# Causal attention: three banks for shifted scores, one for weighted values

### What is the reference?

```python
scores = jnp.einsum('bhqd,bhkd->bhqk', q, k) * scale
causal = jnp.triu(jnp.ones((s, s), dtype=bool), k=1)
scores = jnp.where(causal[None, None], -jnp.inf, scores)
attn = jax.nn.softmax(scores, axis=-1)
out = jnp.einsum('bhqk,bhkd->bhqd', attn, v)
```

### Which lines change?

The shifted scores go round a ring of three banks, and both halves share one bank for the weighted values. The counts that start with credits follow. `keep_out` of the half before stands after the second head of the second key tile, where it stood after the fourth.

```diff
--- before.py
+++ after.py
@@ -496,7 +496,8 @@
         s2_ready, p_ready, pv_done, o_copied, oT_ready, o_step = (sem(n) for n in ("s2", "pr", "pv", "oc", "ot", "os"))
         nm_step, max_kept = sem("nq"), sem("mk")
         pool_past = sem("pp")
-        BANK_S1, BANK_S2, BANK_PV, BANK_T = 0, SCORES, SCORES + 2, SCORES + 4
+        RING = 3
+        BANK_S1, BANK_S2, BANK_PV, BANK_T = 0, SCORES, SCORES + RING, SCORES + RING + 1
         later = lambda it: not isinstance(it, int) or it > 0
 
         def iterations(engine, body):
@@ -629,7 +630,7 @@
                 def shifted_score(it, side, c, kt, h, u):
 
                     pe.wait_ge(p_ready, it * NU + u + 1)
-                    bank = BANK_S2 + u % 2
+                    bank = BANK_S2 + u % RING
                     q0 = max(c * CH, kt * P)
                     n = (c + 1) * CH - q0
                     diag = q0 == kt * P
@@ -642,20 +643,20 @@
 
                 def weigh(it, side, c, kt):
 
-                    pe.wait_ge(p_ready, it * NU + BASE[c] + (kt + 1) * G0 + 2)
+                    pe.wait_ge(p_ready, it * NU + BASE[c] + (kt + 1) * G0 + RING)
                     if kt == 0:
                         if c == 0:
                             pe.wait_ge(v_ready, it + 1)
                         pe.wait_ge(o_copied, 2 * it + c + 1)
                     lo = max(0, kt * P - c * CH)
                     for h in range(G0):
-                        last = nc.tensor.matmul(ps[32 * h:32 * h + 32, BANK_PV + c, lo:CH], values[side][:, kt, h, :],
+                        last = nc.tensor.matmul(ps[32 * h:32 * h + 32, BANK_PV, lo:CH], values[side][:, kt, h, :],
                                                 probs[pv_of(c, kt) % 3][:, h, lo:CH], start=(kt == 0),
                                                 stop=(kt == KT[c] - 1))
                     last.then_inc(pv_done, 1)
 
                 def turn_out(it, c):
-                    pe.wait_ge(o_copied, 2 * it + 3 + c)
+                    pe.wait_ge(o_copied, 2 * it + 2 + c)
                     for j in range(TPC):
                         t = c * TPC + j
                         last = nc.tensor.transpose(ps[:, BANK_T, j * P:(j + 1) * P], oT[:, t * P:(t + 1) * P],
@@ -721,14 +722,14 @@
             @block.scalar
             def _(act):
                 nc.scalar.preload_act_table_set("exp_and_others")
-                act.sem_inc(p_ready, 2)
-                act.sem_inc(o_copied, 2)
+                act.sem_inc(p_ready, RING)
+                act.sem_inc(o_copied, 1)
                 act.sem_inc(oT_ready, 2)
 
                 def keep_out(it, c):
                     act.wait_ge(pv_done, NPV * it + pv_of(c, KT[c]))
                     act.wait_ge(oT_ready, 2 * it + c + 1)
-                    nc.scalar.activation(oT[:, c * CH:(c + 1) * CH], ps[:, BANK_PV + c, :],
+                    nc.scalar.activation(oT[:, c * CH:(c + 1) * CH], ps[:, BANK_PV, :],
                                          ACT.Copy).then_inc(o_copied, 1)
 
                 def keep_max(it, c):
@@ -750,7 +751,7 @@
                             lo = max(0, kt * P - c * CH)
                             for h in range(G0):
                                 act.wait_ge(s2_ready, it * NU + u + 1)
-                                nc.scalar.activation(probs[pv_of(c, kt) % 3][:, h, lo:CH], ps[:, BANK_S2 + u % 2, 0:CH - lo],
+                                nc.scalar.activation(probs[pv_of(c, kt) % 3][:, h, lo:CH], ps[:, BANK_S2 + u % RING, 0:CH - lo],
                                                      ACT.Exp, scale=HD0 ** -0.5).then_inc(p_ready, 1)
                                 u += 1
                                 if kt == 1 and h == 0:
@@ -758,10 +759,11 @@
                                         keep_max(it, 1)
                                     elif follow:
                                         keep_max(it + 1, 0)
-                            if kt == 1 and c:
-                                keep_out(it, 0)
-                            elif kt == 1 and later(it):
-                                keep_out(it - 1, 1)
+                                if kt == 1 and h == 1:
+                                    if c:
+                                        keep_out(it, 0)
+                                    elif later(it):
+                                        keep_out(it - 1, 1)
 
                 iterations(act, body)
                 keep_out(NIT - 1, 1)
```

### What does the profiler show before the change?

How to read it: one execution, slowest core, us unless ns; L and a number is a source line. 1 busy time by engine, 2 the same in 40 slices (tenths; PEclk the granted TensorE clock), 3 DMA queues, 4 the chain that set the end, 5 groups by cost and what they waited for, 6 DMA issues and landing times. The chain is left out here.

```text
span 2826.3 us, 45571 instructions
## 1 busy us (share of the span) xinstructions
PE 2342.5 (83%) x14122; PEld 1155.5 (41%) x14170; DVE 1932.1 (68%) x2984; ACT 1334.3 (47%) x2845; POOL 966.8 (34%) x791
## 2 busy tenths in 40 slices
PE   6499999998489999968577777766999887999877
PEld 3134444443333333323123232323666543666643
DVE  6777777773544444458898889876888634888833
ACT  3256666666232222225554545534666523666622
POOL 3411111110200000023666666645666323666511
PEclk9799999999689999989799999987999998999999
DMA  4400000000000000000000000010111100111101
GB/s 142 96 13 27 26 23 23 23 26 4 12 0 0 0 0 0 0 0 1 0 1 0 1 0 0 0 59 18 31 28 31 24 0 5 31 28 32 28 4 30
DMA packets 45029, 54.17 MB, mean 19 GB/s; under 512 B 8400, under 2 KB 36048, under 8 KB 44496
## 3 DMA queue, kind: packets, MB, share of 16 engines
q1 hardware_dynamic: 44880, 52.26, 6.8%
HBM read 25.63 MB, written 9.44 MB: 12 GB/s over the span
## 5 line engine op out<-in xcount | busy, mean ns | idle before, releaser
L786 DVE TENSOR_REDUCE at_pm<-ps 128x1 f32<-128x512 f32 (+3 forms) x768 | 391.8, 553 | 126.2 <-PE ps L617 79.9
L753 ACT ACTIVATE at_p<-ps 128x512 f32<-128x512 f32 (+3 forms) x768 | 350.2, 488 | 193.3 <-PE ps L639 145.8
L1493 POOL TENSOR_TENSOR sc_seen<-hT 128x1024 f32<-128x1024 f32 x128 | 301.0, 2352 | 186.6 <-DVE hT L1549 150.6
L1549 DVE TENSOR_TENSOR_SCAN hT<-sc_decay,ps 128x1024 f32<-128x1024 f32 x128 | 292.6, 2286 | 19.3 <-ACT sc_decay L1457 13.5
L1394 PE MATMUL ps<-sc_seen,ident 128*128 128x512 f32 x512 | 263.6, 639 | 36.7 <-POOL sc_seen L1493 26.9
L617 PE MATMUL ps<-at_k,at_q 125*128 125x512 bf16 (+3 forms) x768 | 252.1, 331 | 42.9 <-DMA at_k<-qk_parts 34.6
L1103 ACT ACTIVATE mi_gate<-ps,w_odd 128x512 f32<-128x512 f32 (+1 forms) x136 | 93.4, 687 | 331.5 <-PE ps L1062 315.3
L636 PE MATMUL ps<-at_q,at_k 128*128 128x512 bf16 (+3 forms) x720 | 234.6, 327 | 17.3 <-ACT at_p L753 6.9
L1462 ACT ACTIVATE hT<-ps 128x1024 f32<-128x1024 f32 x128 | 131.0, 1023 | 221.3 <-POOL sc_seen L1493 128.7
L1870 ACT ACTIVATE la_p<-ps,la_nm 128x128 f32<-128x128 f32 x512 | 182.0, 381 | 112.8 <-DVE la_nm L1928 112.8
L1120 DVE SCALAR_TENSOR_TENSOR mi_up<-ps,w_odd,mi_gate 128x512 f32<-128x512 f32 x128 | 96.1, 751 | 183.5 <-ACT mi_gate L1103 183.5
(11 more groups left out here) (287 smaller groups left out, 4880.1 us busy)
## 6 DMA issues: line engine op xcount, KB each, us to landing
la_vs<-la_v SPq DMA_DIRECT2D x128, 128.0 KB, 2.3
qk_parts<-pj_piece SPq DMA_DIRECT2D x56, 128.0 KB, 2.4
w_odd<-in_w_l1f SPq DMA_DIRECT2D x1, 4361.0 KB, 13.4
at_k<-qk_parts SPq DMA_DIRECT2D x32, 128.0 KB
w_odd<-in_w_l0f SPq DMA_DIRECT2D x1, 3313.5 KB, 15.8
at_q<-qk_parts SPq DMA_DIRECT2D x32, 96.0 KB
resid<-in_x SPq DMA_DIRECT2D x4, 512.0 KB, 7.4
at_q<-qk_parts SPq DMA_DIRECT2D x32, 64.0 KB
```

What stands on the lines that cost most here:

```text
L753: nc.scalar.activation(probs[pv_of(c, kt) % 3][:, h, lo:CH], ps[:, BANK_S2 + u % 2, 0:CH - lo], ACT.Exp, scale=HD0 ** -0.5).then_inc(p_rea ...
L786: nc.vector.tensor_reduce(part_max[side][:, c, h * TPC + qt % TPC, k0 // CH:k0 // CH + 1], ps[:, BANK_S1 + u % SCORES, 0:n], axis=AX.X, op ...
L1493: nc.gpsimd.tensor_tensor(seen[n % 2][:, :], state[n % 2], c_rows[n % 2], ALU.mult).then_inc(weighed, 1)
L1549: nc.vector.tensor_tensor_scan(state[n % 2], decay[n % 2][:, :], flat(BANK_PUSH), 0.0, ALU.mult, ALU.add).then_inc(scanned, 1)
```

### How long did it take before?

| what | value |
|---|---|
| median of 3 runs (lowest to highest) | 2825.13 us (2823.86 to 2831.29) |
| the profiled execution's own time | 2828.16 us |
| its span in the profile | 2826.3 us |
| TensorE matmul busy, whole span | 2342.5 us (83%) |
| VectorE busy, whole span | 1932.1 us (68%) |
| ScalarE busy, whole span | 1334.3 us (47%) |
| row maxima (VectorE, L786), 768 times | 391.8 us |
| exponentials (ScalarE, L753), 768 times | 350.2 us |
| shifted scores (TensorE, L636), first to last start | 150.2 to 695.5 us |

### What did the forecast say?

No single bound in the attention stage: TensorE and ScalarE hand two banks to and fro. 67 us gained, less 24 for the output bank and 5 for VectorE, is 38 us less: 2787 us, range 2762 to 2812.

### What happened to the run time?

The edit saved 1.0% of the run time.

The changed kernel takes 2798.61 us (median of 4 runs, 2795.08 to 2799.42) against 2824.86 us before: a ratio of 0.990, 95% interval 0.9883 to 0.9917. The profiled execution has a span of 2797.0 us, 29.3 us less than before.

The account below looks back on a forecast made before the run.

Parts of the forecast that it names:

- the three things that the prediction added up: Attention rounds: third bank's gain 67 us, wait for the one output bank 24 us, VectorE's maxima 5 us.
- the prediction's picture: Unmasked key tile: with a third bank TensorE runs one unit further ahead, ScalarE has three tiles in hand during the weighing.
- The gain of a key tile: Each of 12 key tiles a round: 0.35 us of 0.60 us waits really gained, about 67 us over 16 rounds.
- The wait for the shared output bank: First weighing of a half waits for the copy of the half before: about 0.75 us, 32 times, 24 us back.
- VectorE's share: Last, short key tiles of a round: VectorE's maxima hold TensorE, which may take another 5 us.
- The way to a slower kernel: VectorE lets 0.1 us per key tile through (19 us), output bank costs 38 us: 2844 us; chance of slower 0.07.

### Why was the prediction right, and which sizes were off?

The forecast was 2787 us, a gain of 38 us; by the medians 26 us were measured, by the profiled executions 29 us. The direction held, and the three things that the prediction added up did happen. All three sizes were off, and that the time fell into the range of 2762 to 2812 us owes much to luck.

**The main cause.** With two banks TensorE may write a shifted score only after the exponential of the shifted score two before it, and it stood still for that; with the third bank it does so no more. With the third bank alone taken back, and the shared output bank and the moved copy kept, the kernel took 2831.68 us (1.0015 of the kernel before, 1.0000 to 1.0029), and a round took 34.37 us again instead of 32.56: the whole gain is the third bank. The trace shows it in the starts of matmuls. In the key tile from which the prediction took its numbers, the matmul that adds a mask to a score, 128 columns, which streams in about 0.055 us, was followed by the next shifted score after 0.36 us; in the same key tile of the changed kernel 0.06 us pass (first the kernel before, then the changed one):

```profile
509.75 0.22 PE L620 MATMUL ps<-at_above,ident_bf 128*128 128x128 bf16 x1
510.11 0.39 PE L636 MATMUL ps<-at_q,at_k 128*128 128x512 bf16 x1
```

```profile
525.08 0.22 PE L621 MATMUL ps<-at_above,ident_bf 128*128 128x128 bf16 x1
525.14 0.38 PE L637 MATMUL ps<-at_q,at_k 128*128 128x512 bf16 x1
```

One half of the prediction's picture is not borne out: ScalarE was to have three tiles in hand during the weighing. It runs dry there as before, and idles 0.51 us ahead of that tile's first exponential before the change and 0.52 us after it:

```profile
509.45 2.16 ACT L753 ACTIVATE at_p<-ps 128x512 f32<-128x512 f32 x4 [0.51 <-PE ps L636]
```

```profile
524.79 2.07 ACT L754 ACTIVATE at_p<-ps 128x512 f32<-128x512 f32 x4 [0.52 <-PE ps L637]
```

What went is the wait behind it: the third shifted score after the weighing no longer needs the first exponential to be done.

**The gain of a key tile, 0.35 us, was multiplied by twelve: 67 us, where 44 us were to be had.** This term was off by most, 23 us. The tile it was read from did gain 0.36 us (3.06 to 2.70), but it is one of the best. Counted by matmul starts, TensorE stood still ahead of shifted scores for 0.1 to 0.4 us in eleven of the twelve key tiles and not at all in one: 2.8 us a round, 0.23 us a tile, 44 us in 16 rounds. This count needs the trace of before alone, and the runs confirm it. With VectorE's maxima cut to 128 columns in both kernels (part of the maxima is left out), and in the changed one the copy of the output moved ahead of its first use, a round went from 34.14 to 31.39 us: 2.75 us, again 44 us. In that pair of runs the steps with shifted tiles of 512 columns gained 0.24 to 0.37 us, the two with 384 columns 0.12 and 0.33 us, and those with 256 or 128 columns 0.01 to 0.20 us. The step from the sixth tile of the second half, which kept its 2.45 us, is the one without a standstill for ScalarE: shorter maxima brought 0.17 to 0.18 us there before and after the change alike, so it was VectorE's already. Elsewhere TensorE's own work became the limit: without the masks of the shifted scores three steps gained all of the masks' 0.22 us.

**The wait for the shared output bank was put at 0.75 us a half, 24 us; it is 0.25 us, 8 us.** With the copy put behind the first four exponentials of the half, where TensorE no longer waits for it, a round was 0.50 us shorter and the kernel took 2791.67 us. The estimate summed durations (0.25 + 0.55 + 0.59 = 1.39 us from the first exponential's end to the copy's), but activations overlap. ScalarE in the second key tile, changed kernel:

```profile
521.61 0.60 ACT L754 ACTIVATE at_p<-ps 128x512 f32<-128x512 f32 x1 [0.69 <-PE ps L637]
522.10 0.25 ACT L739 ACTIVATE at_mr<-ps 16x128 f32<-16x128 f32 x1
522.26 0.57 ACT L754 ACTIVATE at_p<-ps 128x512 f32<-128x512 f32 x1
522.74 0.57 ACT L732 ACTIVATE at_oT<-ps 128x512 f32<-128x512 f32 x1
```

TensorE at the same time:

```profile
522.72 0.38 PE L618 MATMUL ps<-at_k,at_q 125*128 125x512 bf16 x1
522.94 0.22 PE L621 MATMUL ps<-at_above,ident_bf 128*128 128x128 bf16 x1
523.36 1.07 PE L653 MATMUL ps<-at_p,at_v 128*32 128x512 f32 x8 [0.20 <-ACT at_oT L732]
```

The copy ends 1.10 us after the exponential (522.21 to 523.31), and TensorE's last matmul before the weighing starts 0.73 us after it; the prediction gave TensorE 0.6 us. From there to the weighing pass 0.42 us, of which a weighing has some 0.15 us anyway: about 0.3 us are left.

**VectorE's share was put at 5 us; it is 10 us.** With maxima over 128 columns the third bank is worth 2.41 us a round, with full ones 1.81 us. The prediction looked for it in the last, short key tiles, and two of the three places are there (the steps from the fifth and sixth tiles of the second half). The costliest is the one step that grew slower (2.69 to 2.80 us; 2.29 us with short maxima): it follows the shifted tiles of 128 columns at the end of the first half, and VectorE divides the output just ahead of it, in the midst of the maxima; that this division is the reason is read from the trace, and no run moved it. TensorE stood still 0.35 us for ScalarE in it before, and stands still 0.50 us for VectorE now.

The sum from the runs is 44 - 5 - 10 = 29 us, by which the rounds got shorter (the early copy is worth 5 us beside short maxima, 8 us beside full ones). The prediction had the gain 23 us too high, the bank's wait 19 us too high and VectorE's share 5 us too low; the first two errors nearly cancel, and 9 us of error are left in all. That is luck, and not a sign that the terms were well sized.

The way to a slower kernel, that VectorE lets only 0.1 us a key tile through and the single bank costs 1.2 us a half, did not come about. With the copy moved ahead and full maxima a round was 2.31 us shorter than before the change, 0.19 us a tile, and the bank's wait is a fifth of 1.2 us.

The Trainium skill, "Perfetto Trace Analysis", section Optimization Strategy, says that a gap which repeats on the engine that should be saturated can mean too few PSUM buffers. The trace agrees: the standstill ahead of the shifted scores, 0.1 to 0.4 us in eleven of the twelve key tiles, went with one more bank. With three banks none of it is left, so a fourth would have nothing of this wait to remove; no run had four.

### What carries over to other kernels?

In a pipeline of three engines that hand PSUM banks on, a bank taken from a slow pair of buffers (one output per half) and given to the tight ring can pay even if the pair then waits a little; here most of that waiting went when the copy was placed earlier in its engine's program. Read the gain from every kind of step in a round, not from one, and ask for each what the next limit is: the twelve steps here had three different ones, TensorE's own work, VectorE's maxima and the copy of the output. And size a wait by the starts of successive instructions, not by summing durations or listed waits, since both contain time that overlaps: the matmul starts of the kernel before give the 44 us, where a share of one tile's listed waits, times twelve, gave 67 us.

### What did the runs show of the hardware that was not expected?

A weight load's idle time is not a stall of TensorE: 0.84 us are listed before the first load after each weighing of 512 columns, while the weighing's own matmuls stream for 1.00 us, and mostly 0.16 or 0.27 us before the weighings, under the name of the exponential or of the copy alike. ScalarE's activations of 512 columns start 0.48 to 0.49 us apart where each is listed with 0.57 to 0.60 us. And of the time ahead of the first round, where 48 score tiles pass with nothing beside them, VectorE's maxima set some 9 us: the stretch was 23.1 us before the change, and 14.4 us with the maxima over 128 columns alone.
